# A graph-attention layer on one core: three transposes per unit moved from TensorE to transposing DMAs

## The chip, the cores and the metric

The kernel runs on one core of a Trainium2 chip. The metric is device time in microseconds (us) of one execution; the median of three runs is given. A profiled execution is a fourth one, with its own time. Engines are named as in the profile: PE is TensorE (matmuls), PEld its weight loads, DVE is VectorE, ACT is ScalarE, POOL is GpSimd, and SP is SyncE, which only issues DMAs here.

## The reference

64 graphs of 128 nodes with 256 features each, `x` [64,128,256], and an adjacency `adj` [64,128,128] go through one transformer layer in float32 (8 heads of 32, feed-forward of 1024):

```
normed = layernorm(x, g1, b1)
q, k, v = normed @ Wq + bq, normed @ Wk + bk, normed @ Wv + bv       # split into 8 heads
logits = q k^T / sqrt(32) + (2 adj - 1)
w = softmax(logits) * (0.25 + 0.75 adj);  w = w / max(sum(w), 1e-6)
hidden = x + (w v) @ Wo + bo
h2 = layernorm(hidden, g2, b2)
out = hidden + gelu(h2 @ Wf1 + bf1) @ Wf2 + bf2
```

## The kernel before

The work is cut into 16 units of four graphs. `hid` holds all of x in SBUF and becomes the output in place. To come near float32 with float16 matmuls, each operand is split into a high half (`_hi`, rounded to float16) and a low half (`_lo`, the rest), and each product is made of three matmuls (hi x hi, hi x lo, lo x hi). ACT makes nearly all the high halves, and DVE and POOL the low ones.

A matmul contracts over the 128 partitions, so an operand whose nodes lie on the partitions has to be transposed first. Three operands of a unit are: the input normalised for q, k and v (norm 0), the attention's output (in two pairs of graphs) and the input normalised for the feed-forward (norm 1). Before, each goes the same way. ACT's `normalise` (or DVE's `attended`) leaves it in SBUF in float32 (`nrm`, `att`). PE transposes it by matmuls against an identity into one of three PSUM banks (`flex`), in blocks of 128x128: `norm_transposes` (line 570) eight per norm, `att_transposes` (line 643) four per pair. ACT reads the bank and writes the high half (`norm_hi` line 354, `att_hi` line 382), and DVE subtracts and writes the low half (`norm_lo` line 930, `att_lo` line 971). The results are `nT` and `aT`, which PE reads in `qk_piece`, `val_piece`, `ff1_piece` and `project` (helper line 543). The adjacency is also transposed on PE (line 575), and that stays.

PE's work on a unit is: q and k in four pieces of six matmuls of 512 columns, v in two pieces, rough logits for a row maximum (`rough_logits`), the logits (`logits`, two pairs), the mix of the values (`mix_values`, four graphs), `project` (two pairs), feed-forward 1 in eight pieces of six matmuls of 512 columns (`ff1_piece`), and feed-forward 2 in eight quarters of twelve matmuls of 256 columns (`ff2_piece`, line 669).

Units are pipelined in software. Every engine runs `iteration(i)` for i from 0 to 20 (`LEAD` is 5), in an order written out by hand, the same in every iteration; in one iteration an engine works on up to four units. Between engines there are only semaphores, and an engine that waits for one holds up all that stands behind it in its order. Feed-forward 2 of unit u stands at the turn of one PE iteration to the next, with the second logits and the first mix of a younger unit between its quarters. DVE makes the low halves of feed-forward pieces 6 and 7 (`h_lo_part`, line 979), POOL those of pieces 0 to 5 (line 280).

SP issues the loads of `x` (512 KB a unit) and `adj` (256 KB a unit) and the stores of `out` (256 KB a pair, after `finish` on DVE, line 983), each behind a wait.

Of the kernel before, what the change touches and what calls it, by code (L numbers as in the profile page):

```python
# [14 lines left out]
def gnn_layer(nc, x, adj, Wq, bq, Wk, bk, Wv, bv, Wo, bo, g1, b1, g2, b2, Wf1, bf1, Wf2, bf2, out):  # L15
# [21 lines left out]
    LEAD = 5  # L37
# [9 lines left out]
    with ctx:  # L47
# [38 lines left out]
        nT = [(sb(f"nT_hi{k}", [P, DC, T], F16), sb(f"nT_lo{k}", [P, DC, T], F16)) for k in range(2)]  # L86
# [18 lines left out]
        aT_hi, aT_lo = sb("aT_hi", [P, DC, 2 * N], F16), sb("aT_lo", [P, DC, 2 * N], F16)  # L105
# [42 lines left out]
        norm_T = [sem(f"norm_T{k}") for k in range(2)]  # L148
        norm_T_hi = [sem(f"norm_T_hi{k}") for k in range(2)]
        norm_T_lo = [sem(f"norm_T_lo{k}") for k in range(2)]  # L150
# [8 lines left out]
        att_T, att_T_hi, att_T_lo = sem("att_T"), sem("att_T_hi"), sem("att_T_lo")  # L159
# [16 lines left out]
        def first(u):  # L176
            return isinstance(u, int) and u == 0

# [10 lines left out]
        def _(sp):  # L189
# [7 lines left out]

            def store(u, m):
                w = u * U + 2 * m
                sp.wait_ge(out_ready, u * 2 + m + 1)  # L200
                sp.dma_start(out[bass.ds(w, 2), :, :].rearrange("b p n -> p b n"),
                             hid[:, bass.ds(w, 2), :]).then_inc(stored, 16)
# [6 lines left out]
            load_adj(0)  # L209
# [5 lines left out]
            sp.wait_ge(x_loaded, 16)  # L215
            load_x(1)
# [5 lines left out]
                         allow_slow_non_contiguous=True).then_inc(small_loaded, 16)  # L222
            for row, b in ((bo_row, bo), (bf2_row, bf2)):
                sp.dma_start(row[:, :], b.rearrange("(a n) -> a n", a=1).to_broadcast([P, D])).then_inc(small_loaded, 16)
            sp.dma_start(raw_f1, Wf1.rearrange("(c p) n -> p c n", p=P)).then_inc(w_loaded[4], 16)
            sp.dma_start(raw_f2, Wf2.rearrange("(c p) n -> p c n", p=P)).then_inc(w_loaded[5], 16)

            def iteration(i):
                if live(i - 2) and not first(i - 2):
                    sp.wait_ge(adj_T, i - 2)  # L230
                    load_adj(i - 2)
                if not isinstance(i, int) or i + 2 < UNITS:
                    sp.wait_ge(x_loaded, i * 16 + 32)
                    load_x(i + 2)
                if live(i - 5):
                    store(i - 5, 0)
                if live(i - 5):
                    store(i - 5, 1)
# [5 lines left out]
        def _(pool):  # L244
# [33 lines left out]

            def h_lo_part(u, f):
                pool.tensor_tensor(h_lo[:, f, :], h32[:, f % 4, :], h_hi[:, f, :], ALU.subtract).then_inc(h_lo_pool, 1)  # L280

            def iteration(i):
                if live(i - 5):
                    pool.wait_ge(moments[1], i - 4)
                    inv_std(1, i - 5)
                if live(i - 4):
# [4 lines left out]
                    pool.wait_ge(val_hi, i * 2 - 6)  # L291
                    val_lo_part(i - 4, 1)
                    pool.wait_ge(p_hi_ready, i * 4 - 13)
                    p_lo_part(i - 4, 2)
                    pool.wait_ge(p_hi_ready, i * 4 - 12)
                    p_lo_part(i - 4, 3)
                if live(i - 5):
                    pool.wait_ge(normed[1], i * 2 - 8)
                    add_bias(1, i - 5)
                if live(i - 3):  # L300
                    if first(i - 3):
                        pool.wait_ge(small_loaded, 80)
                    add_bias(0, i - 3)
                if live(i - 5):
                    if first(i - 5):
                        pool.wait_ge(w_made, 6)
                    pool.wait_ge(h_hi_ready, i * 8 - 39)
                    h_lo_part(i - 5, 0)
                    pool.wait_ge(h_hi_ready, i * 8 - 38)
                    h_lo_part(i - 5, 1)  # L310
                    pool.wait_ge(h_hi_ready, i * 8 - 37)
                    h_lo_part(i - 5, 2)
                    pool.wait_ge(h_hi_ready, i * 8 - 36)
                    h_lo_part(i - 5, 3)
                    pool.wait_ge(h_hi_ready, i * 8 - 35)
                    h_lo_part(i - 5, 4)
                    pool.wait_ge(h_hi_ready, i * 8 - 34)
                    h_lo_part(i - 5, 5)
                if live(i - 1):
                    pool.wait_ge(moments[0], i)  # L320
                    past(pool, normed[0], i * 2 - 2)
                    inv_std(0, i - 1)
                if live(i - 3):
                    pool.wait_ge(val_hi, i * 2 - 5)
                    val_lo_part(i - 3, 0)
# [4 lines left out]
        def _(act):  # L330
# [22 lines left out]
            def norm_hi(k, u, c, of):  # L353
                act.activation(nT[k][0][:, c, :], of[:, :], ACT.Copy).then_inc(norm_T_hi[k], 1)
# [26 lines left out]
            def att_hi(u, pr, of):  # L381
                act.activation(aT_hi[:, :, :].rearrange("p c t -> p (c t)"), of[:, :], ACT.Copy).then_inc(att_T_hi, 1)
# [8 lines left out]
            def iteration(i):  # L391
                if live(i - 5):
                    normalise(1, i - 5, 1)
                if live(i - 4):
                    act.wait_ge(p_ready, i * 4 - 14)
                    p_hi_part(i - 4, 1)
                if live(i - 5):
                    act.wait_ge(norm_T[1], i * 2 - 9)
                    norm_hi(1, i - 5, 0, flex[1])
                    act.wait_ge(norm_T[1], i * 2 - 8)  # L400
                    norm_hi(1, i - 5, 1, flex[2])
                if live(i - 2):
                    normalise(0, i - 2, 1)
                if first(i - 3):
                    weight_hi(3, w_qkvo["o"][0], raw[:, 3, :, :], WS)
                if live(i - 4):
                    act.wait_ge(logit_moved, i * 4 - 13)
                    exp_of(i - 4, 2)
                    val_hi_part(i - 4, 1)
                    act.wait_ge(logit_moved, i * 4 - 12)  # L410
                    exp_of(i - 4, 3)
                    table_of(ACT.Gelu)
                if live(i - 3):
                    act.wait_ge(qk, i * 4 - 11)
                    qk_hi_part(i - 3, 0, flex[1])
                if live(i - 4):
                    act.wait_ge(p_ready, i * 4 - 13)
                    p_hi_part(i - 4, 2)
                if live(i - 5):
                    act.wait_ge(ff1_done, i * 8 - 39)  # L420
                    gelu(i - 5, 0, flex[0])
                if live(i - 3):
                    act.wait_ge(qk, i * 4 - 10)
                    qk_hi_part(i - 3, 1, flex[2])
                if live(i - 4):
                    act.wait_ge(p_ready, i * 4 - 12)
                    act.wait_ge(mixed_done, i * 4 - 14)
                    p_hi_part(i - 4, 3)
                if live(i - 3):
                    act.wait_ge(qk, i * 4 - 9)  # L430
                    qk_hi_part(i - 3, 2, flex[1])
                    act.wait_ge(qk, i * 4 - 8)
                    qk_hi_part(i - 3, 3, flex[0])
                if live(i - 5):
                    act.wait_ge(ff1_done, i * 8 - 38)
                    gelu(i - 5, 1, flex[2])
                if live(i - 4):
                    act.wait_ge(att_T, i * 2 - 7)
                    att_hi(i - 4, 0, flex[1])
                if first(i - 5):  # L440
                    weight_hi(5, wf2_hi, raw_f2, WS)
                if live(i - 5):
                    act.wait_ge(gelu_done, i * 8 - 39)
                    h_hi_part(i - 5, 0)
                if first(i - 1):
                    act.wait_ge(gains_set, 1)
                    weight_hi(0, w_qkvo["q"][0], raw[:, 0, :, :], gain_q)
                if live(i - 5):
                    act.wait_ge(ff1_done, i * 8 - 37)
                    gelu(i - 5, 2, flex[0])  # L450
                if live(i - 3):
                    act.wait_ge(adj_T, i - 2)
                    adj_scaled(i - 3, flex[0])
                    act.wait_ge(shift_T, i * 2 - 5)
                    rows_of_shift(i - 3, 0)
                if live(i - 5):
                    act.wait_ge(gelu_done, i * 8 - 38)
                    h_hi_part(i - 5, 1)
                    act.wait_ge(ff1_done, i * 8 - 36)
                    gelu(i - 5, 3, flex[2])  # L460
                    act.wait_ge(gelu_done, i * 8 - 37)
                    h_hi_part(i - 5, 2)
                if live(i - 3):
                    adj_weight(i - 3, flex[0])
# [701 lines left out]
```

## Time and profile before

| | |
|---|---|
| median of three runs | 730.95 us (729.5 to 731.42) |
| the profiled execution: its time | 733.26 us |
| the profiled execution: span of the core | 731.2 us |
| TensorE's mean granted clock over the span | 0.978 |
| instructions | 20756 |

The profile covers the span from the first instruction to the last; 2.06 us of the execution's time lie outside it. Busy shares are means over a stretch. A line number is that of a helper, so that one line (543) stands for q, k, v, projection, mix and feed-forward 1 alike. PE's busy time counts each matmul to its modelled end and so overlaps; the price of a matmul in a stream is the distance from one start to the next.

### The profile page before, as it was taken

How to read it: one execution, taken by the hardware profiler on the slowest of the kernel's cores; microseconds unless marked ns; L12 is line 12 of the kernel's file. 1: busy time of each engine (PE TensorE's matmuls, PEld its weight loads, DVE VectorE, ACT ScalarE, POOL GpSimd, SP SyncE). 2: the span in 40 equal slices, each digit the busy share in tenths (PEclk: the TensorE clock that was granted, in tenths of full speed). 3: DMA queues.
4: the chain of work that ended last, by engine and by line, in shares of the span. 5: the costliest groups of instructions: out<-in, count | busy, mean ns of one | idle time of the engine just before them, and what ended most of it. 6: DMA issues, size and time to landing. Idle time of an engine off the chain costs nothing.

```text
span 731.2 us, 20756 instructions
## 1 busy us (share of the span) xinstructions
PE 683.1 (93%) x8596; PEld 486.4 (67%) x8596; DVE 528.8 (72%) x955; ACT 529.7 (72%) x845; POOL 460.3 (63%) x361
## 2 busy tenths in 40 slices
PE   4688599999999999999999999999999999999996
PEld 3366368676676767667676766767686767767655
DVE  4578989787786868778687877778696877677411
ACT  5265878687786867778686877869686878768661
POOL 3045586767567676756757676666777775757640
PEclk9869899999999999999999999999999999999998
DMA  7501010100101010010101001000001000000000
GB/s 227 158 11 46 1 45 17 50 21 19 43 29 43 14 57 14 14 43 29 43 25 47 14 14 43 29 16 30 17 16 31 17 16 17 30 1 31 2 29 30
DMA packets 31153, 25.24 MB, mean 35 GB/s; under 512 B 3840, under 2 KB 30848, under 8 KB 31104
## 3 DMA queue, kind: packets, MB, share of 16 engines
q1 hardware_dynamic: 30016, 23.48, 10.3%
q10 hardware_dynamic: 1088, 1.05, 0.4%
q8 instruction: 38, 0.62, 0.4%
q14 instruction: 11, 0.09, 0.0%
HBM read 16.13 MB, written 8.39 MB: 34 GB/s over the span
## 4 chain that ended last, share of the span: by engine, by line
PE 79%; DVE 12%; ACT 3%; issue 3%; DMA 2%; SPq 1%; POOL 0%; DVEq 0%; ACTq 0%
PE flex L543 39%; PE flex L669 22%; PE mixed L543 5%; DVE h_lo L979 3%; DVE shift L943 3%; PE logit L621 3%; PE flex L570 3%; DMA hid<-in_x 2%; PE flex L643 2%; PE mixed L636 2%; PE logit L613 1%; DVE v L939 1%; DVE hid L976 1%; PE mixed L531 1%; PE logit L601 1%
## 5 line engine op out<-in xcount | busy, mean ns | idle before, releaser
L277 POOL TENSOR_TENSOR p_lo<-p,p_hi 128x1024 f16<-128x1024 f32 x64 | 148.3, 2327 | 58.1 <-ACT p_hi L379 58.1
L280 POOL TENSOR_TENSOR h_lo<-h,h_hi 128x512 f16<-128x512 f32 x96 | 110.0, 1160 | 74.6 <-ACT h_hi L389 71.1
L669 PE MATMUL flex<-wf_hi,h_hi 128*128 128x256 f16 x512 | 140.6, 275 | 13.2 <-DVE h_lo L979 13.1
L669 PE MATMUL flex<-wf_lo,h_hi 128*128 128x256 f16 x512 | 140.3, 274 | 0.0
L669 PE MATMUL flex<-wf_hi,h_lo 128*128 128x256 f16 x512 | 140.3, 274 | 0.0
L385 ACT ACTIVATE h<-flex,bias_folded 128x512 f32<-128x512 f32 x128 | 87.9, 687 | 60.1 <-PE flex L543 58.3
L543 PE MATMUL flex<-nT_hi,wf_hi 128*128 128x512 f16 x256 | 97.2, 380 | 2.9 <-DVE hid L983 1.6
L543 PE MATMUL flex<-nT_hi,wf_lo 128*128 128x512 f16 x256 | 97.0, 379 | 0.0
L543 PE MATMUL flex<-nT_lo,wf_hi 128*128 128x512 f16 x256 | 97.0, 379 | 0.0
L948 DVE TENSOR_TENSOR e<-logit,adjT 128x1024 f32<-128x1024 f32 x64 | 75.4, 1219 | 26.4 <-PE logit L621 26.4
L272 POOL TENSOR_TENSOR v_lo<-v,v_hi 128x512 f16<-128x512 f32 x32 | 47.7, 1490 | 65.4 <-ACT v_hi L369 65.4
L953 DVE TENSOR_TENSOR p<-e,weight 128x1024 f32<-128x1024 f32 x64 | 78.2, 1223 | 11.1 <-ACT e L376 11.1
L389 ACT ACTIVATE h_hi<-h 128x512 f16<-128x512 f32 x128 | 76.6, 627 | 0.0
L349 ACT ACTIVATE nrm<-hid,offset,rstd 128x256 f32 (+1 forms) x128 | 67.6, 590 | 12.3 <-POOL offset L261 12.3
L379 ACT ACTIVATE p_hi<-p 128x1024 f16<-128x1024 f32 x64 | 67.2, 1049 | 12.2 <-DVE p L953 11.3
L943 DVE TENSOR_REDUCE shift<-logit 128x16 bf16<-128x2048 f32 x32 | 73.0, 2280 | 0.0
L376 ACT ACTIVATE e<-e 128x1024 f32<-128x1024 f32 x64 | 65.4, 1046 | 4.7 <-DVE e L948 4.7
L669 PEld LDWEIGHTS flex<-wf_hi,h_hi 128*128 128x128 f16 x512 | 50.3, 98 | 24.0 <-issue 10.7
L921 DVE BATCH_NORM_STATS2 bn<-hid 128x6 f32 (+1 forms) x128 | 47.4, 413 | 11.3 <-DMA hid<-in_x 11.2
L255 POOL TENSOR_TENSOR minus_mean<-mv,minus_one 128x4 f32<-128x4 f32 x32 | 25.1, 784 | 47.3 <-DVE mv L926 47.3
L669 PEld LDWEIGHTS flex<-wf_hi,h_lo 128*128 128x128 f16 x512 | 50.3, 98 | 6.1
L669 PEld LDWEIGHTS flex<-wf_lo,h_hi 128*128 128x128 f16 x512 | 50.3, 98 | 5.7
(124 smaller groups left out, 1724.5 us busy)
## 6 DMA issues: line engine op xcount, KB each, us to landing
hid<-in_x SPq DMA_DIRECT2D x16, 512.0 KB, 4.5
out<-hid SPq DMA_DIRECT2D x32, 256.0 KB, 2.2
adj_sb<-in_adj SPq DMA_DIRECT2D x16, 256.0 KB, 2.8
h_hi<-in_L_gnn_Wf SPq DMA_DIRECT2D x1, 1024.0 KB, 6.8
h_lo<-in_L_gnn_Wf SPq DMA_DIRECT2D x1, 1024.0 KB, 9.3
h<-in_L_gnn_Wq ACTq DMA_DIRECT2D x1, 256.0 KB, 4.4
h<-in_L_gnn_Wk ACTq DMA_DIRECT2D x1, 256.0 KB, 6.2
h<-in_L_gnn_Wv ACTq DMA_DIRECT2D x1, 256.0 KB, 6.6
```

Of the source, the lines that this page charges most:

```text
L277: pool.tensor_tensor(p_lo[s][:, :], p32[s][:, :], p_hi[s][:, :], ALU.subtract).then_inc(p_lo_ready, 1)
L280: pool.tensor_tensor(h_lo[:, f, :], h32[:, f % 4, :], h_hi[:, f, :], ALU.subtract).then_inc(h_lo_pool, 1)
L349: ins = act.activation(nrm[k][:, j, :], hid[:, bass.ds(u * U + j, 1), :].rearrange("p a n -> p (a n)"), ACT.Identity, bias=offset[k][:, j: ...
L376: act.activation(e32[j][:, :], e32[j][:, :], ACT.Exp, scale=EXP_SCALE).then_inc(exp_ready, 1)
L379: act.activation(p_hi[j % 2][:, :], p32[j % 2][:, :], ACT.Copy).then_inc(p_hi_ready, 1)
L385: act.activation(h32[:, f % 4, :], of[:, :], ACT.Gelu, bias=bias_folded[:, 4 + f:5 + f], scale=1.0 / WS).then_inc(gelu_done, 1)
L389: act.activation(h_hi[:, f, :], h32[:, f % 4, :], ACT.Copy).then_inc(h_hi_ready, 1)
L543: mm = pe.matmul(dst, lhs, rhs, start=(n == 0), stop=(n == len(pairs) - 1))
L669: mm = pe.matmul(dst[:, jj * D:(jj + 1) * D], lhs, rhs, start=(f == 0 and n == 0), stop=(f == FC - 1 and n == 2))
L943: dve.tensor_reduce(shift[:, :].rearrange("p (r x) -> p r x", x=HD)[:, :, 0:2 * DC], logit[:, :].rearrange("p (r s q) -> p r s q", r=HC, q ...
L948: dve.tensor_tensor(e32[j][:, :].rearrange("p (r c q) -> p r c q", r=HC, c=DC), logit_of(j % 2), adjT[:, j, :].unsqueeze(1).unsqueeze(1).t ...
L953: dve.tensor_tensor(p32[j % 2][:, :].rearrange("p (h q) -> p h q", q=P), e32[j][:, :].rearrange("p (h q) -> p h q", q=P), weight[:, j, :]. ...
```

## The change

The three transposes of a unit leave PE. ACT now rounds the float32 operand where it lies, in SBUF, into a high half (`n16`, `a16`), DVE or POOL writes the low half beside it, and SP issues a DMA with `transpose=True` for each half, SBUF to SBUF: 128x1024 float16 (256 KB) for each half of a norm, 128x512 (128 KB) for each half of a pair of the attention's output. That is eight transposing DMAs a unit, 1.5 MB. `nT` now has the layout [partition, graph, chunk, node], so the moving operand of a 512-column matmul is four runs of 128 elements. PE waits for the DMAs' semaphores.

```
+            def norm_T(k, u, part):
+                sp.dma_start(nT[k][part][:, :, :, :].rearrange("p j c t -> p (j c) t"),
+                             n16[k][part][:, :, :].rearrange("p j d -> p (j d)"), transpose=True)\
+                    .then_inc(nT_ready[k][part], 16)
+            def att_T(u, pr, part):
+                sp.dma_start(aT[pr][part][:, :, :, :].rearrange("p j c t -> p (j c) t"),
                             a16[part][:, :, :].rearrange("p j d -> p (j d)"), transpose=True)\
                    .then_inc(aT_ready[part], 16)
-            def norm_hi(k, u, c, of):
-                act.activation(nT[k][0][:, c, :], of[:, :], ACT.Copy).then_inc(norm_T_hi[k], 1)
+            def norm_hi(k, u, half):
+                js = slice(2 * half, 2 * half + 2)
+                act.activation(n16[k][0][:, js, :], nrm[k][:, js, :], ACT.Copy).then_inc(norm_hi_ready[k], 1)
-            def norm_transposes(k, u, c, dst):
-            def att_transposes(u, pr, dst):
```

All the orders are new, and `LEAD` is 7; PE still works on units i-4 to i-7 over four iterations. SP's order in an iteration, where the waits are what holds it:

```
wait out_ready (2nd half of unit i-7);  store(i-7, 1)
wait norm_hi_ready[1]; norm_T(1, i-6, hi);   wait norm_lo_ready[1]; norm_T(1, i-6, lo)
wait att_T_hi; att_T(i-5, 0, hi);            wait att_lo_ready; att_T(i-5, 0, lo)
wait adj_T; load_adj(i-3)
wait att_T_hi; att_T(i-5, 1, hi);            wait att_lo_ready; att_T(i-5, 1, lo)
wait x_loaded; load_x(i)
wait out_ready (1st half of unit i-6);  store(i-6, 0)
wait norm_hi_ready[0], val of unit i-4; norm_T(0, i-3, hi)
wait norm_lo_ready[0], norm_lo_pool[0]; norm_T(0, i-3, lo)
```

Between the wait and the transposing DMA stands a `sp.nop(nofuse=True)`. `nT[0]` exists once, so the norm 0 of a unit can only be transposed after the last `val_piece` of the unit before it. PE's order in an iteration:

```
ff2(i-7) quarter 0; logits(i-5, 1); ff2(i-7) quarters 1 to 5; mix(i-5, 0); ff2(i-7) quarters 6, 7
wait nT_ready[0]; qk(i-4, 0); val(i-4, 0); mix(i-5, 1); qk(i-4, 1 to 3); mix(i-5, 2); rough(i-4, 0)
wait nT_ready[1]; ff1(i-6, 0), ff1(i-6, 1); adjacency transposes; ff1(i-6, 2), ff1(i-6, 3); mix(i-5, 3)
logits(i-4, 0); ff1(i-6, 4 to 6); wait aT_ready; project(i-5, 0); rough(i-4, 1); ff1(i-6, 7)
val(i-4, 1); wait aT_ready; project(i-5, 1)
```

On POOL, `h_lo_part` for pieces 6 and 7 is added (DVE no longer has it), and the second half of norm 0's low half. In the prologue, the loads of units 1 and 2 are issued later in SP's list than before, and the two feed-forward weights (1 MB each) after that of unit 2; the load of unit 3 waits for that of unit 2, and the first transposing DMA stands behind both.

## Rows read from the trace of the kernel before

**Rows 1.** The page: busy time of the engines, and the chain that ended last.
```profile
PE 683.1 (93%) x8596; PEld 486.4 (67%) x8596; DVE 528.8 (72%) x955; ACT 529.7 (72%) x845; POOL 460.3 (63%) x361
PE 79%; DVE 12%; ACT 3%; issue 3%; DMA 2%; SPq 1%; POOL 0%; DVEq 0%; ACTq 0%
```

**Rows 2.** Windows of one iteration each: length, busy time by engine, clock, DMA.
```profile
411.26:453.51 42.25, 41.13 (x535) 29.39 (x535) 32.73 (x59) 32.33 (x54) 28.68 (x22) 1.00 0.10 31
...
494.57:535.63 41.06, 41.05 (x535) 29.37 (x535) 31.88 (x59) 32.33 (x53) 29.18 (x23) 1.00 0.07 21
```

**Rows 3.** The chain in order of time: start, length, what.
```profile
115.52 5.41 PE flex L669 x48
...
504.06 2.64 PE flex L669 x24
506.70 3.88 PE flex L543 x18
...
658.81 5.41 PE flex L669 x48
664.22 0.33 PE logit L613 x16
664.55 0.67 PE logit L621 x48
...
701.98 9.25 PE flex L543 x42
```

**Rows 4.** Waits: who waited for whom, total, times, longest.
```profile
PE flex L669 <- DVE h_lo L979: 13.1, 11, 2.2
...
SPq L201 <- DVE hid L983: 440.1, 32, 32.6
```

**Rows 5.** Timeline of PE in one iteration: start, length, instruction.
```profile
502.24 1.04 PE L570 MATMUL flex<-ident,nrm 128*128 128x128 f32 x8
503.11 0.18 PE L543 MATMUL mixed<-v_hi,p_hi 128*128 128x33 f16 x1
...
503.92 0.27 PE L669 MATMUL flex<-wf_hi,h_hi 128*128 128x256 f16 x1
...
515.54 0.66 PE L643 MATMUL flex<-ident,att 128*128 128x128 f32 x4
...
516.03 0.18 PE L543 MATMUL mixed<-v_hi,p_hi 128*128 128x33 f16 x1
```

**Rows 6.** Groups by form: busy time, mean ns of one, idle time before.
```profile
L280 POOL TENSOR_TENSOR h_lo<-h,h_hi 128x512 f16<-128x512 f32 x96 | 110.0, 1160 | 74.6 <-ACT h_hi L389 71.1 <-DVE wf_lo L886 3.2
...
L389 ACT ACTIVATE h_hi<-h 128x512 f16<-128x512 f32 x128 | 76.6, 627 | 0.0
...
L930 DVE TENSOR_TENSOR nT_lo<-flex,nT_hi 128x512 f16<-128x512 f32 x64 | 42.3, 683 | 5.6 <-ACT nT_hi L354 4.1
...
L354 ACT ACTIVATE nT_hi<-flex 128x512 f16<-128x512 f32 x64 | 34.7, 587 | 14.0 <-PE flex L570 14.0
...
L983 DVE SCALAR_TENSOR_TENSOR hid<-flex,hid 128x512 f32<-128x512 f32 x16 | 11.0, 686 | 16.3 <-PE flex L669 16.3
```

**Rows 7.** One line of the kernel, DVE's low halves from SBUF: min/median/max ns.
```profile
L979 DVE TENSOR_TENSOR h_lo<-h,h_hi x32: 691/1065/1635, 110.9 to 716.3; 128x512 f16<-128x512 f32 x32
```

**Rows 8.** DMA issues: count, KB each, median us from issue to landing.
```profile
hid<-in_x SPq DMA_DIRECT2D x16, 512.0 KB, 4.5
out<-hid SPq DMA_DIRECT2D x32, 256.0 KB, 2.2
...
h_hi<-in_L_gnn_Wf SPq DMA_DIRECT2D x1, 1024.0 KB, 6.8
```

**Rows 9.** Timeline of the first 20 us: SP's issues and PE's first q.
```profile
5.47 0.39 SPq L191 DMA_DIRECT2D hid<-in_x  x1
...
9.44 1.43 SPq L224 DMA_DIRECT2D bo_row<-in_L_gnn_bo  x1
...
17.14 0.58 PE L543 MATMUL flex<-nT_hi,wq_hi 128*128 128x512 f16 x1 [2.06 <-DVE nT_lo L930]
```

More of the change, by code:

```diff
@@ L228, in iteration @@
             def iteration(i):
[L229 to L234, printed above, removed]
-                if live(i - 5):
-                    store(i - 5, 0)
-                if live(i - 5):
-                    store(i - 5, 1)
+                if live(i - 7):
+                    sp.wait_ge(out_ready, i * 2 - 12)
+                    store(i - 7, 1)
@@ L566, in _ @@
             pe.wait_ge(row_picked, 2)
-            def norm_transposes(k, u, c, dst):
-                for j in range(U):
-                    mm = pe.transpose(dst[:, j * P:(j + 1) * P], nrm[k][:, j, c * P:(c + 1) * P], ident[:, :])
-                mm.then_inc(norm_T[k], 1)
             def adj_transposes(u, dst):
@@ new lines, in iteration @@
+                if live(i - 5):
+                    pe.wait_ge(att_ready, i * 4 - 17)
+                    pe.wait_ge(p_lo_ready, i * 4 - 16)
+                    mix_values(i - 5, 3)
+                if live(i - 4):
+                    pe.wait_ge(shift_rows_ready, i * 2 - 7)
+                    logits(i - 4, 0)
+                if live(i - 6):
+                    past(pe, gelu_done, i * 8 - 45)
+                    ff1_piece(i - 6, 4, flex[2])
+                if first(i - 4):
+                    shift_in_ff1_bias()
@@ new lines, in iteration @@
+                if live(i - 4):
+                    pe.wait_ge(logit_moved, i * 4 - 14)
+                    rough_logits(i - 4, 1)
+                if live(i - 6):
+                    past(pe, gelu_done, i * 8 - 41)
+                    ff1_piece(i - 6, 7, flex[0])
+                if first(i - 3):
+                    shift_in_biases()
+                if live(i - 4):
+                    if live(i - 6):
+                        pe.wait_ge(gelu_done, i * 8 - 42)
+                    elif live(i - 4):
+                        pe.wait_ge(weight_ready, i - 3)
+                    val_piece(i - 4, 1, flex[1])
+                    pe.wait_ge(shift_ready, i * 2 - 6)
+                    shift_transposes(i - 4, 1)
@@ L1067, in iteration @@
+                if first(i - 4):
                     dve.wait_ge(bias_made, 1)
@@ L1141, in _ @@
+                if live(i - 7):
+                    dve.wait_ge(ff2_done, i * 2 - 12)
+                    finish(i - 7, 1, flex[0])
+                if first(i - 4):
+                    weight_lo(3, *w_qkvo["o"], raw[:, 3, :, :], WS)
+                if live(i - 5):
+                    dve.wait_ge(recip_ready, i * 4 - 19)
+                    attended(i - 5, 0)
             steady(dve, iteration)
```

961 lines of the change are left out of this document (453 added, 508 removed).

## The prediction

> **What bounds the kernel now.** I read the page first. PE is busy 93% of the span and holds 79% of the chain that ended last, while DVE, ACT and POOL are at 72, 72 and 63% [rows 1]. So a gain must come out of PE's stream, or out of the waits in it. The chain in order of time then shows the stages. The four-quarter block of feed-forward 2 that opens an iteration first starts at 115.52 us, and for the fourteenth unit at 658.81 [rows 3]. The span is thus 115.5 of filling, 13 periods in 543.3, and 72.4 of draining. The windows show two kinds of period: 42.25 and 41.06 us [rows 2], and 8 x 42.25 + 5 x 41.06 gives the 543.3. In the shorter kind PE is busy for 41.05 of 41.06 us at full clock, and its starts follow one another without a gap: there the period is PE's own work. In the longer kind 1.19 us more pass; the waits name who is late: PE for DVE's low halves of feed-forward pieces 6 and 7, 11 times and 13.1 us in all [rows 4].
>
> **What leaves PE.** Prices are from start to next start in PE's timeline: eight transposes of a norm take 503.11 - 502.24 = 0.87 us, four of a pair 516.03 - 515.54 = 0.49 [rows 5]. A unit has two norms and two pairs: 2 x 0.87 + 2 x 0.49 = 2.72 us. The period of PE's own work becomes 41.06 - 2.72 = 38.34. The moving operand in four runs adds no matmul and no column, so I cost it at nothing; no row shows it. The 1.19 us go too: no low half of feed-forward stays on DVE. What is late next there would be POOL's piece 7.
>
> **What goes to the other engines.** ACT rounds from SBUF (627 ns, as `h_hi`) where it rounded from PSUM (587): six of 0.04 = 0.24 us a unit more, on 32.3 [rows 2, 6]. POOL gets two pieces of `h_lo` and half a norm of the same size, 3 x 1.16 = 3.5, and goes from 29.2 to about 32.7. DVE loses two `h_lo` of 1.07 and one of its four norm halves of 0.68; the other three and the two attention halves now read SBUF twice. Such a read took 0.69 at the least and 1.64 at the most [rows 7], against 0.68 from PSUM: 5 x 0 to 1.0 more, so DVE ends between 29 and 34. All three stay under 38.34, but at 76 to 89% of it. I add 0.3 us a period for waits this may leave; bounds are 0 (they waited without cost at 41.06) and 2 (see the rivals).
>
> **What SP now does.** A period has eight transposing DMAs. No row shows one. The nearest are plain transfers: a store of 256 KB lands 2.2 us after its issue, a load of 512 KB after 4.5, one of 1 MB after 6.8 [rows 8], so another 256 KB in the queue costs 2.3 / 2 = 1.15; an issue holds SP for 0.39 to 0.43 when nothing blocks it [rows 9]. What matters is where PE waits, and behind what each DMA stands in SP's order, since SP does one thing at a time; SP's longest waits already are for `finish`, 440 us in 32 stores [rows 4].
>
> Count from the start of feed-forward 2 in PE's new order, with a quarter at 2.64 / 2 = 1.32, six wide matmuls at 3.88 / 3 = 1.29, logits at 0.33 + 0.67 = 1.00 and a mix at 503.92 - 503.11 = 0.81 [rows 3, 5].
>
> Norm 0: the next `qk_piece` is due after eight quarters, one logits and one mix: 8 x 1.32 + 1.00 + 0.81 = 12.4. Its transposing pair is ready to go at the end of the previous iteration, but stands behind `store(i-6, 0)`, which waits for `finish` after the fourth quarter: 4 x 1.32 + 1.00 + 0.69 [rows 3, 6] = 7.0. The store's issue ends at 7.4. High and low half together are 512 KB, 4.5 us, and the store's 256 KB in front of them cost 1.15: they land at 13.1, 0.7 us late. This is the tightest place.
>
> Norm 1: its pair stands behind `store(i-7, 1)`, free 0.69 after the last quarter, at 13.0 or 13.1. It lands at 13.5 + 4.5 + 1.15 = 19.1. `ff1_piece` 0 is due four wide pieces, one `val_piece` (as a quarter), two mixes and a rough later than 12.4: 20.5 and some. Margin 1.4. Attention's second pair: from the fourth mix to the last `project` PE has one logits, four wide pieces, a `project` and a `val_piece`, 8.8 us; the work between (about 1 on DVE, 0.6 on ACT, up to 1.6 on DVE) and 256 KB in all (0.9 of issues, 2.2) take 6.3. Margin 2.5.
>
> So with plain prices one wait of 0.7 us arises. The bounds: from below 0, if the pair moves while the store still waits for its receipt. From above: if each 128x128 block (32 KB) is a transfer of its own with an issue of 0.43, a pair of 16 blocks holds SP for 6.9, and the last lands 2.2 later, at 16.5: 4.1 us late. I take 0.7, nearer to the plain end, because the transfer is one instruction over whole rows of the same number of bytes. The new period is 38.34 + 0.7 + 0.3 = 39.3.
>
> The page "VectorE: DVE Perf Modes" of the Trainium skill (The three transpose paths) speaks against the change: it gives 1309 ns for a 128x128 block in 16 bits through the DMA and 390 through TensorE. The trace has the second at about 0.11 to 0.12 for a float32 block in a stream (0.87 / 8, 0.49 / 4), and nothing for the first. By that figure the 48 blocks of a unit would be an estimated 63 us, and the time about 1065 us, as in the third rival.
>
> **Filling and draining.** First q was at 17.14 [rows 9]. Now the load of unit 1 is issued after the small loads, at about 9.4 (where the first of the rows was issued before) instead of 5.47. It lands at 13.9; the load of unit 2 follows, lands at 18.4; SP then issues unit 3's and the first transposing DMAs, at 19.2, behind 2 MB of weights and 512 KB of x. At 1.15 per 256 KB, with some 2 us of the weights done by then, that queue and the pair need 10 to 11 us: first q at about 29.5, 12 later. In the rest of the filling some 4 us of transposes go and three DMA hops come (attention, norm 1, the next norm 0), each 2 to 3 dearer than PE's transposes: +3 to +5 in all, less what the late start lets weights and biases get ready: together +13, so 128.5 (120 to 136). Draining has two hops of unit 15 on its path (before its last feed-forward 1 at 701.98 [rows 3], and before its last projections): +3 to +4 each, and loses 2.7 of transposes: 76.7 (72 to 81).
>
> **The sum.** 128.5 + 13 x 39.3 + 76.7 = 716.1 of span, 15.1 less than 731.2. With the 2.06 outside it 718.2 against the profiled 733.26. The median of the runs is 2.3 lower than the profiled time, so I predict 716 against 730.95.
>
> **The rivals.**
> 1. PE is the bound throughout: the pairs land in time, and filling costs less. For it: the pair misses by only 0.7, and PE ran without a gap at 41.06 [rows 2]. Against: every DMA is behind a store. 124 + 13 x 38.5 + 75 = 699.5, so 699.
> 2. The other side: transposing DMAs work block by block, the pair of norm 0 takes 9.1 us from its first issue, and PE waits 4.1 us at q in every unit: period 42.6 (38.34 + 4.1 and about half of the 0.3, which the longer wait hides): 128.5 + 553.8 + 76.7, so 759. It decides once the pair with the store's share takes over 5.0 + 2.1 = 7.1 us from 7.4 on, as 13 periods of 40.45 use up the gain. For it: no row shows a transposing DMA as cheap as a copy. Against: nothing else in SP's order would be late.
> 3. SP or the DMA queue becomes the bound of the period: the eight DMAs take longer than 38.3 us. From rows, if each block took a whole landing by itself, 48 x 2.2 = 106 us a unit, 16 x 106, about 1700. Against: a 1 MB transfer of 128 rows took only 6.8 [rows 8]. By the figure of the Trainium skill's page named above it would be an estimated 16 x 63 + 60, about 1065.
> 4. ACT or POOL becomes the bound, or POOL's piece 7 is late for the second quarter of feed-forward 2, with the turn of an iteration about 1 us later: period 40.4, 730.
> 5. The change does not do what it says, because PE's wait merely moves from transposes to semaphores in full: the 2.72 come back as idle time, 731.
>
> **How the numbers follow.** Forecast 0.42, with its own range 704 to 728; first rival 0.15; second 0.23 (732 to 775, as the pair takes 7 to 10 us); third 0.10; fourth 0.08; fifth 0.02. What a measurement can tell from no change is about 0.3%, 2 us. Faster: 0.41 + 0.15 + 0.02 = 0.58. Same: 0.01 + 0.02 + 0.04 + 0.02 = 0.09. Slower: 0.21 + 0.10 + 0.02 = 0.33. The range leaves out the third rival, the top of the second and the best of the first: 694 to 772.
>
> **What would show it.** PE's L570 and L643 gone and L669 no longer waiting for DVE's L979. A steady distance between feed-forward blocks of about 39.3, with PE idle before q (L543 wq) for some 0.7, released by a DMA into `nT`. In SP's queue the issues of `nT` right behind the store of the first pair, at 7.4 after the block's start. First q at 29.5. Issue to landing of a 256 KB transposing DMA: 2 to 5 us confirms the price, over 7 makes the prediction wrong to the slow side. It would also be wrong if ff1 or `project` waited for their DMAs for over 1 us, or if POOL's L280 became PE's releaser.

## The result, and the profile after

The changed kernel takes 733.25 us (median of 18 runs, 730.92 to 734.46) against 730.12 for the kernel before (18 runs, 728.02 to 732.89): a ratio of the means of 1.0036, 95% interval 1.0024 to 1.0048. It is slower by some 0.4%, where 2% faster was forecast. The change did what it says, and 22 us did go; they came back elsewhere.

The page of the changed kernel (busy time, the DMA queue that SP issues to, the chain that ended last, and the DMA issues with the median from issue to landing), against [rows 1, 8]:

```profile
PE 653.0 (89%) x8212; PEld 451.5 (62%) x8212; DVE 541.2 (74%) x923; ACT 534.9 (73%) x845; POOL 497.3 (68%) x409
...
q1 hardware_dynamic: 132416, 48.66, 31.1%
...
PE 65%; DVE 19%; DMA 6%; issue 4%; SPq 3%; POOL 2%; ACT 1%; DVEq 0%; POOLq 0%
...
nT_hi<-n_hi SPq DMA_TRANSPOSE x32, 3.3
nT_lo<-n_lo SPq DMA_TRANSPOSE x32, 3.1
aT_hi<-a_hi SPq DMA_TRANSPOSE x32, 2.4
```

PE does 30 us less, but its share of the chain falls from 79 to 65% and DVE's rises from 12 to 19%: PE now waits more, and most of all for DVE. The DMAs themselves hold 6%.

To see where, both kernels are cut at the same two places: where the first quarter of feed-forward 2 of the first unit starts, and that of the fourteenth. (The forecast cut the kernel before at the second quarter, 2.5 us later; lengths of stages are not touched by that.) Windows of the kernel before, filling, 13 periods, draining:

```profile
0.00:113.05 113.05, 84.14 (x1030) 57.51 (x1030) 81.67 (x162) 69.12 (x107) 53.35 (x54) 0.88 0.26 79
113.05:656.33 543.28, 534.25 (x6944) 381.97 (x6942) 418.29 (x739) 418.34 (x673) 371.85 (x280) 1.00 0.09 27
656.33:731.20 74.87, 64.72 (x627) 46.87 (x624) 28.83 (x56) 42.26 (x67) 35.06 (x28) 0.97 0.07 22
```

The same of the changed kernel, then one of its steady periods and its thirteenth (columns: length, busy time of PE, PEld, DVE, ACT and POOL, granted clock, DMA share, GB/s):

```profile
0.00:124.45 124.45, 82.41 (x982) 54.94 (x983) 87.25 (x166) 74.28 (x116) 61.65 (x62) 0.84 0.39 93
124.45:645.67 521.22, 503.41 (x6632) 350.90 (x6630) 424.58 (x706) 419.98 (x667) 397.11 (x316) 1.00 0.33 69
645.67:731.70 86.03, 67.21 (x602) 45.64 (x599) 29.41 (x52) 40.68 (x64) 38.49 (x32) 0.90 0.17 38
...
246.11:286.76 40.65, 38.88 (x512) 27.01 (x510) 32.70 (x56) 32.64 (x53) 31.03 (x26) 1.00 0.31 71
607.34:645.67 38.33, 38.33 (x512) 27.02 (x510) 30.21 (x47) 29.79 (x47) 28.69 (x20) 1.00 0.30 56
```

Filling +11.4, periods -22.1, draining +11.2: +0.5 us, as the two profiled spans differ (731.7 and 731.2; the medians lie 3.1 apart). The thirteenth period is PE's own work alone, 38.33 us. The first takes 40.34 us, the next six 40.65 to 40.68 (called steady here), the eighth to tenth 40.24 to 40.36, and the last three 39.23, 38.41 and 38.33. In the steady one PE stops three times, by its timeline (the bracket is the idle time before and what ended it). The `shift` in it is the row maximum of one pair of graphs: DVE takes it (line 941) from PE's rough logits, and PE transposes it (line 678) for the logits.

```profile
259.15 0.38 PE L620 MATMUL flex<-nT_hi,wq_hi 128*128 128x512 f16 x1 [0.48 <-DMA nT_lo<-n_lo]
...
271.12 0.23 PE L678 MATMUL logit<-ident_bf,shift 128*128 128x128 bf16 x1 [0.18 <-DVE shift L941]
...
285.16 0.23 PE L678 MATMUL logit<-ident_bf,shift 128*128 128x128 bf16 x1 [1.05 <-DVE shift L941]
```

At the first of them, q, SP's order is what PE waits for. The pair of norm 0 goes out behind the store of a pair of graphs:

```profile
253.77 0.39 SPq L219 DMA_DIRECT2D out<-hid  x1
254.45 1.27 SPq L208 DMA_TRANSPOSE nT_hi<-n_hi  x1
255.93 1.23 SPq L208 DMA_TRANSPOSE nT_lo<-n_lo  x1
```

The bracket counts from the modelled end of the instruction before. From start to start the stops are larger. This table gives, from the same timeline and those of three experiments below, how long after the start of the period's first quarter each piece starts (us):

| period that starts at | q | ff1 | 1st shift | project 0 | 2nd shift | next period |
|---|---|---|---|---|---|---|
| changed, 607.34 (no stop) | 12.44 | 21.01 | 24.04 | 32.47 | 36.93 | 38.33 |
| changed, 246.11 | 13.04 | 21.64 | 25.01 | 33.47 | 39.05 | 40.65 |
| norm 0 first, 243.13 | 12.39 | 21.00 | 24.03 | 32.45 | 38.02 | 39.68 |
| row maximum first, 240.12 | 13.03 | 21.63 | 25.03 | 33.48 | 38.09 | 39.70 |
| all three, 240.42 | 12.39 | 21.03 | 24.06 | 32.48 | 37.09 | 38.70 |

Of the 2.32 us that the changed kernel's steady period loses, 0.60 come at q, 0.34 between ff1 and the first shift, 1.12 between `project` 0 and the second shift and 0.20 behind it. Between q and ff1, and between the first shift and `project`, only 0.03 each.

Why the second shift is late stands in DVE's timeline:

```profile
281.25 0.69 DVE L974 SCALAR_TENSOR_TENSOR hid<-flex,hid 128x512 f32 x1 [1.55 <-PE flex L620]
281.85 0.39 DVE L914 TENSOR_TENSOR tick_out<-quarter 128x1 f32<-128x1 f32 x1
282.17 0.74 DVE L918 BATCH_NORM_STATS2 bn<-hid 128x6 f32 x2
282.83 2.27 DVE L941 TENSOR_REDUCE shift<-logit 128x16 bf16<-128x2048 f32 x1
```

DVE waits for `project` 0 to add the residual, then takes the statistics of a unit that comes two iterations later, and only then the row maximum, which ends at 285.10; PE's shift starts at 285.16. In the last three periods there are no such units left, the statistics fall away, and so does the stop.

The end of the run, all engines' timeline:

```profile
688.24 1.14 ACT L429 ACTIVATE n_hi<-nrm 128x512 f16<-128x512 f32 x2
...
689.03 5.62 SPq L219 DMA_DIRECT2D out<-hid  x2
...
694.75 1.28 SPq L208 DMA_TRANSPOSE nT_hi<-n_hi  x1
...
699.33 0.59 PE L620 MATMUL flex<-nT_hi,wf_hi 128*128 128x512 f16 x1 [5.81 <-issue]
```

The last unit's `n_hi` is ready at 689.38. SP stands at `store(i-7, 1)`, whose `finish` needs PE's last quarter, and issues the pair at 694.75. (The low half was ready at 691.91, also before that.) PE idles 5.8 us, and its first matmul behind that takes 0.59 us. A window of what follows:

```profile
699.30:703.00 3.70, 3.67 (x9) 1.35 (x10) 0.00 (x0) 0.69 (x1) 0.00 (x0) 0.50 0.02 4
```

The granted clock is 0.50 there, the lower of its two levels (1.2 GHz), where it was 1.00 up to the stop (681.27 to 693.50). PE also stopped for 2.46 us at the same place of the unit before, at 664.82.

### The profile page after: what moved, and what is told of

Its sections match the earlier page's. It is cut to its first block, busy times and chain, and to the rows that moved or that the text cites. A ratio compares the mean times of both kernels' runs of the same rounds, so it can differ in the third digit from the quotient of the medians.

```text
span 731.7 us, 20162 instructions
## 1 busy us (share of the span) xinstructions
PE 653.0 (89%) x8212; PEld 451.5 (62%) x8212; DVE 541.2 (74%) x923; ACT 534.9 (73%) x845; POOL 497.3 (68%) x409
## 3 DMA queue, kind: packets, MB, share of 16 engines
q10 hardware_dynamic: 1088, 1.05, 0.4%
## 4 chain that ended last, share of the span: by engine, by line
PE 65%; DVE 19%; DMA 6%; issue 4%; SPq 3%; POOL 2%; ACT 1%; DVEq 0%; POOLq 0%
PE flex L620 34%; PE flex L733 19%; DVE shift L941 8%; PE mixed L620 4%; DVE p L951 4%; DMA nT_lo<-n_lo 3%; PE logit L693 3%; DVE kT L933 2%; SPq L208 2%; PE logit L685 1%; DMA hid<-in_x 1%; DVE bn L918 1%; PE mixed L708 1%; DVE v L937 1%; DMA nT_hi<-n_hi 1%
## 5 line engine op out<-in xcount | busy, mean ns | idle before, releaser
L345 POOL TENSOR_TENSOR h_lo<-h,h_hi 128x512 f16<-128x512 f32 x128 | 151.5, 1191 | 80.3 <-ACT h_hi L464 75.3
L333 POOL TENSOR_TENSOR p_lo<-p,p_hi 128x1024 f16<-128x1024 f32 x64 | 138.8, 2179 | 57.6 <-ACT p_hi L454 57.6
L620 PE MATMUL flex<-nT_hi,wf_hi 128*128 128x512 f16 x256 | 99.6, 389 | 10.4 <-issue 5.8
L951 DVE TENSOR_TENSOR p<-e,weight 128x1024 f32<-128x1024 f32 x64 | 105.3, 1647 | 0.3 <-ACT e L451 0.3
L620 PE MATMUL flex<-nT_lo,wf_hi 128*128 128x512 f16 x256 | 99.1, 387 | 0.0
L946 DVE TENSOR_TENSOR e<-logit,adjT 128x1024 f32<-128x1024 f32 x64 | 77.6, 1214 | 2.5 <-PE logit L693 2.5
L981 DVE SCALAR_TENSOR_TENSOR hid<-flex,hid 128x512 f32<-128x512 f32 (+1 forms) x32 | 22.1, 692 | 69.4 <-PE flex L733 69.4
L423 ACT ACTIVATE nrm<-hid,offset,rstd 128x256 f32<-128x256 f32 (+1 forms) x128 | 67.4, 587 | 5.9 <-POOL offset L317 5.9
L328 POOL TENSOR_TENSOR v_lo<-v,v_hi 128x512 f16<-128x512 f32 x32 | 36.6, 1143 | 40.7 <-ACT v_hi L444 40.7
L620 PE MATMUL mixed<-v_hi,p_hi 128*128 128x33 f16 x512 | 45.6, 178 | 14.3 <-POOL p_lo L333 12.8
```

What stands on the lines that cost most here:

```text
L333: pool.tensor_tensor(p_lo[s][:, :], p32[s][:, :], p_hi[s][:, :], ALU.subtract).then_inc(p_lo_ready, 1)
L423: ins = act.activation(nrm[k][:, j, :], hid[:, bass.ds(u * U + j, 1), :].rearrange("p a n -> p (a n)"), ACT.Identity, bias=offset[k][:, j: ...
L620: mm = pe.matmul(dst, lhs, rhs, start=(n == 0), stop=(n == len(pairs) - 1))
L946: dve.tensor_tensor(e32[j][:, :].rearrange("p (r c q) -> p r c q", r=HC, c=DC), logit_of(j % 2), adjT[:, j, :].unsqueeze(1).unsqueeze(1).t ...
L951: dve.tensor_tensor(p32[j % 2][:, :].rearrange("p (h q) -> p h q", q=P), e32[j][:, :].rearrange("p (h q) -> p h q", q=P), weight[:, j, :]. ...
```

## The experiments

Theory A: the transposes did leave PE, and the order of the work around the new transfers gave the time back, at places that have nothing to do with each other. Theory B: DVE, held up by POOL, is the bound, and a wait that is removed comes back as another. Theory C: the transposing transfers slow the kernel as such. Each run is the changed kernel but for the edit (experiment 6: the kernel before but for the edit); all are compared with the kernel before.

**1. The norm 1 pair ahead of the store.**

```
 def iteration(i):                      # SP
+    wait norm_hi_ready[1]; norm_T(1, i-6, hi); wait norm_lo_ready[1]; norm_T(1, i-6, lo)
     wait out_ready; store(i-7, 1)
-    wait norm_hi_ready[1]; norm_T(1, i-6, hi); wait norm_lo_ready[1]; norm_T(1, i-6, lo)
```

> SyncE issues the two norm 1 transposes of a unit ahead of the store that it waits for in front of them. Theory A (the 2.72 us of transposes per period did leave TensorE and were given back by the order of the work in front of and behind the new transfers): the drain shortens. In the changed kernel the last pair issues at 694.75 and 696.13 though n_hi was ready at 689.4, so the last 1 D -> FC layer would start some 5 us earlier, and the one before it some 4 us earlier; 6 to 10 us off the time, all of it behind 640 us; steady periods stay at 40.65 us. Theory B (VectorE, slowed by GpSimd on the same memory, is the bound, and any reordering only moves a wait): the drain gains no more than 2 us. Theory C (the transposing transfers themselves slow the kernel): 0 us, since they are as many and as long.

722.9 us, 0.9901 (0.988 to 0.9921): 9.9 us less than the changed kernel (1.0036 - 0.9901 = 0.0135 of 730). Its draining, by windows, and the last stop, by PE's timeline:

```profile
646.11:721.80 75.69, 63.61 (x602) 44.81 (x599) 29.39 (x52) 40.54 (x64) 38.46 (x32) 0.95 0.18 43
```

```profile
691.97 0.38 PE L620 MATMUL flex<-nT_hi,wf_hi 128*128 128x512 f16 x1 [1.60 <-issue]
```

86.03 became 75.69, with the steady periods as in the changed kernel; that is A's forecast. 3.6 us of it came in the stage of the last unit but one (35.60 to 32.02), where the stop at ff1 is gone, and 6.7 in that of the last (31.85 to 25.15). There the stop shrank from 5.8 to 1.6 us, and the matmul behind it takes 0.38 us, no longer 0.59: the clock was not lowered here, and that of the draining is 0.95, where it was 0.90.

**2. The norm 0 pair ahead of the store.** PE now waits itself for the sum that the store had waited for.

```
-    wait out_ready; store(i-6, 0)      # SP
     wait norm_hi_ready[0] ...; norm_T(0, i-3, hi); ...; norm_T(0, i-3, lo)
+    wait out_ready; store(i-6, 0)
+    if live(i - 7): pe.wait_ge(out_ready, i * 2 - 13)     # PE, before val_piece(i - 4, 0)
```

> SyncE issues the two norm 0 transposes of the next unit ahead of the store(i-6,0) that stands in front of them; TensorE waits for that half's last sum by itself. Theory A: the waits of the first q matmul for nT_lo in steady periods (0.5 us in five of them) go, and periods that had them get 0.4 to 0.6 us shorter; the row maximum's wait (1.1 us per period) stays, since it lies on VectorE. 2 to 5 us off the time. Theory B: the waits for nT_lo go and the wait for the shift grows by as much; time within 1 us. Theory C: 0 us.

725.19 us, 0.9933 (0.9912 to 0.9954), 7.5 us less, and so more than expected. The stop at q is gone, and with it the one at the first shift (the table): 0.97 us a period, where 0.4 to 0.6 was expected. The first shift was late because q was: with q on time, DVE's fourth weighted product starts just ahead of POOL's addition of a bias row and is not held up by it (the last section has the rows). The wait for the second shift stayed at 1.1 us. B had it grow.

In the eighth to tenth periods, however, the edit gave nothing: they take 40.24 to 40.34, and PE waits in them for DVE's `qT` (0.29 to 0.40), the first shift (0.32) and the second (1.05). In the changed kernel the same waits stand in the ninth and tenth, where q is not late.

**3. The row maximum first.**

```
+    wait rough_done; maximum(i-5, 1)   # DVE, behind residual(i-6, 0)
     wait x_loaded; tick(); stats(0, i-2, 0)
-    wait rough_done; maximum(i-5, 1)
```

> VectorE takes the second row maximum ahead of the statistics of the unit that comes two later (and of the small operation in front of them). Theory A: TensorE's idle time ahead of the second shift transposes (1.05 us per period in the steady stretch) goes, the period drops from 40.65 to 39.5 us in some ten periods, and the time by 9 to 11 us. Theory B: VectorE only moves 0.9 us of work behind the maximum; the period stays within 0.2 us of 40.65 and another TensorE wait for VectorE takes the place. Theory C: the period stays.

721.71 us, 0.9887 (0.9866 to 0.9907), 10.9 us less; the period went from 40.65 to 39.70. DVE's timeline:

```profile
275.27 0.69 DVE L974 SCALAR_TENSOR_TENSOR hid<-flex,hid 128x512 f32 x1 [1.56 <-PE flex L620]
275.87 2.28 DVE L941 TENSOR_REDUCE shift<-logit 128x16 bf16<-128x2048 f32 x1
278.07 0.42 DVE L914 TENSOR_TENSOR tick_out<-quarter 128x1 f32<-128x1 f32 x1
```

**4. Later loads of weights.** In the filling, the loads of both feed-forward weights and of unit 3 go behind the first norm 0 pair.

```
-    load raw_f1; load raw_f2           # SP's prologue; load_x(3) at iteration 3's start
     norm_T(0, 0, hi); norm_T(0, 0, lo)
+    load raw_f1; load raw_f2; load_x(3)
```

> The loads of the two feed-forward weight matrices and of the fourth unit's rows move behind the first pair of norm 0 transposes in SyncE's order. Theory A: nT_hi of the first unit issues when n_hi is there (14.8 us, was 17.28 us with an issue of 3.75 us), nT_lo behind GpSimd's part at 18.1 us (was 21.21 us); TensorE's first q matmul starts at 21 to 22 us (was 26.44 us) and the first matmul of the second feed-forward layer 4 to 5 us before 124.6 us; the time falls by 4 to 5 us. Rival: the fill is bound by weights or by VectorE behind the first q; then the first q comes earlier but the second feed-forward layer starts within 1 us of 124.6 us and the time stays.

734.41 us, 1.0065 (1.0042 to 1.0088): no gain. The rival was right. First q did come at 21.55, but PE stopped again, and ACT's timeline has the reason:

```profile
30.81 0.61 PE L623 MATMUL flex<-nT_hi,wq_hi 128*128 128x512 f16 x1 [4.58 <-DVE qT L936]
```

```profile
24.72 2.19 ACT L417 ACTIVATE wf_hi<-h_hi,gain_f 128x1024 f16<-128x1024 f32 x2 [9.89 <-DMA h_hi<-in_L_gnn_Wf]
```

ACT rounds the first feed-forward weight ahead of its q, and that weight now came later.

**5. The three edits of order together** (1, 2 and 3).

> The three edits of order together: both norm pairs ahead of the stores in front of them, and the second row maximum ahead of the statistics. Theory A (separate waits, each given back by order): the gains add. Alone, norm 1 first took 0.9901, norm 0 first 0.9933 and the row maximum first 0.9887 of the time of before, against 1.0036 for the change as it was made: 9.9, 7.5 and 10.9 us, together 28 us, 704 us; the steady period falls from 40.65 to 38.7 us, near the 38.34 us that TensorE's own work takes in the last periods. Theory B (both edits of the steady period, 39.67 and 39.70 us, shorten the one same loop of VectorE, which then is the bound): the period stays at 39.6 us and the time comes to 711 to 714 us.

705.86 us, 0.9665 (0.9642 to 0.9688): 27.1 us less than the changed kernel, where the three single gains add up to 28.3. In the steady periods the two gains of 0.97 and 0.95 add, so these waits were separate, as A has it, and B is out there. In the eighth to tenth periods they do not: 39.53 to 39.54 us, where the row maximum alone gave 39.53 to 39.55. Windows of a steady period and of the draining:

```profile
629.60:704.90 75.30, 63.20 (x602) 44.48 (x599) 29.42 (x52) 40.55 (x64) 38.47 (x32) 0.95 0.19 43
240.42:279.12 38.70, 38.55 (x513) 27.04 (x511) 30.91 (x57) 32.44 (x53) 31.57 (x26) 1.00 0.35 74
```

**6. The kernel before, with h_lo pieces 6 and 7 on POOL** (the part of the change that has nothing to do with transposes).

```
+    wait h_hi_ready; h_lo_part(i-5, 6); wait h_hi_ready; h_lo_part(i-5, 7)     # POOL
-    the same two on DVE (a tick() in place of the second); PE waits for POOL's count alone
```

> The kernel before, with only the one part of the change that has nothing to do with transposes: pieces 6 and 7 of h_lo go from VectorE to GpSimd, behind piece 5, and the second feed-forward layer waits for GpSimd alone. If the 1.19 us by which eight of the thirteen periods of before exceed 41.06 us is that wait for VectorE, the periods become 41.06 us throughout and the time falls by 8 to 9.5 us (0.988 of before). Rival: GpSimd's two more pieces come later than VectorE's did, so the wait stays under another name: within 0.3% of before.

731.03 us, 1.002 (1.0002 to 1.0037): within 0.3%. The wait for `h_lo` is gone in the steady periods, and another stands in its place; a window, and PE's timeline in the next period:

```profile
236.38:278.23 41.85, 41.28 (x536) 29.35 (x534) 30.88 (x58) 32.21 (x53) 30.44 (x24) 1.00 0.10 31
```

```profile
247.25 1.09 PE L574 MATMUL flex<-ident,nrm 128*128 128x128 f32 x8 [0.56 <-ACT nrm L353]
```

42.25 became 41.85, not 41.06 [rows 2]: behind DVE's low halves, ACT's normalising for PE's transposes was next. The periods that had taken 41.06 became 41.72, but for the last.

**7. Four more transposing transfers a unit**, 128 KB each.

```
+    def more_T(u, n): sp.dma_start(extra, w_qkvo["q"] high half, transpose=True)   # one behind each pair
```

> The changed kernel with four more transposing transfers in every unit (128 KB each, of a weight matrix into a tile that nobody reads), one behind each of the four pairs in SyncE's order: twelve in place of eight. It costs work of nobody but SyncE and the DMA engines. Theory A (the transfers cost 1.2 us of SyncE and engine time that is idle anyway): the steady period stays within 0.3 us of 40.65 and the time within 4 us. Theory C (the transfers slow the kernel, by their engine time or by the memory that they take from the other engines, so that eight of them cost the 2.3 us per period that the change has lost): four more of the smaller size cost 0.8 to 1.2 us per period, 11 to 17 us in all.

732.55 us, 1.0035 (1.002 to 1.005), just what the changed kernel takes; the period is the same to 0.01 us at a DMA share of 0.37. A window and the issues:

```profile
246.22:286.87 40.65, 38.81 (x513) 26.99 (x511) 32.43 (x56) 32.63 (x53) 30.73 (x26) 1.00 0.37 84
```

```profile
extra<-wq_hi SPq DMA_TRANSPOSE x64, 2.6
```

C is out: four more transfers, as transfers, cost nothing that shows here, and with all eight in place experiment 5's steady period is 38.70.

**8. POOL's additions of bias rows later**, behind its p_lo and v_lo parts.

```
-    add_bias(1, i-6); add_bias(0, i-4)          # POOL
     p_lo_part(i-5, 3); val_lo_part(i-4, 0)
+    add_bias(1, i-6); add_bias(0, i-4)
```

> The changed kernel with GpSimd's two additions of bias rows (2.35 and 3.34 us) behind its p_lo and v_lo parts of the same iteration, so that they no longer run beside VectorE's fourth weighted product. In the changed kernel that product took 2.79 us while GpSimd's 2.35 us addition ran, and ended 1.1 us behind it; the other three took 1.2 us. If the two engines keep each other out, its mean falls from 1.65 to some 1.22 us (four per unit). Theory A (the period is set by TensorE's waits for the row maximum and for nT_lo, and VectorE idles between): the period stays within 0.2 us of 40.65 us and the time within 3 us of the change's 732. Theory B (VectorE held up by GpSimd is the bound): the period falls by 1 us or more, the time by 10 us or more.

728.81 us, 0.9976 (0.9959 to 0.9993), 4.4 us less than the changed kernel. The weighted product (DVE, groups by line; the changed kernel's first, then this one's) became faster as expected:

```profile
L951 DVE TENSOR_TENSOR p<-e,weight 128x1024 f32<-128x1024 f32 x64 | 105.3, 1647 | 0.3 <-ACT e L451 0.3
```

```profile
L951 DVE TENSOR_TENSOR p<-e,weight 128x1024 f32<-128x1024 f32 x64 | 82.9, 1297 | 0.2 <-ACT e L451 0.2
```

The steady period fell by 0.23 us only (40.65 to 40.42); q is still late in it, but PE no longer stops at the first shift, and at the second 0.43 us in place of 1.05. In exchange it waits 0.39 us for DVE's move of logits and 0.26 for ACT. 1.4 us less work a unit on DVE is worth little where DVE idles between its waits. In the ninth and tenth periods it is worth more, 0.67 and 0.70 us (40.36 and 40.35 to 39.69 and 39.65): the waits for `qT` and for the first shift are gone there, so in these two B's hold-up was real. And 2.7 us came in the filling (the first feed-forward 2 at 121.75, from 124.45). The total lies a little outside A's 3 us, far from B's 10.

**9. The same on top of the three edits.**

> The three edits of order and, on top of them, GpSimd's two additions of bias rows behind its p_lo and v_lo parts. With the three edits the steady period is 38.7 us and later ones 39.5 us, TensorE's own work 38.3. Theory A: the 0.3 us waits for qT, for the shift and for v in the later periods are what VectorE's long product leaves, so those periods fall to 38.4 to 38.9 us, some 3 us off in all, 703 us. Theory B: 1 us per period cannot be had any more, since TensorE's work is 38.3; at most 5 us. Against both: h_lo comes 2 us later on GpSimd, and the second feed-forward layer waits for it; then the time rises.

710.02 us, 0.9701 (0.967 to 0.9732): 2.6 us slower than the three edits without it, though the two intervals overlap. In the profiles the 13 periods take 4.1 us more (510.19 against 506.13), and the filling 1.2 less. The periods became 39.3 in all but the last, from 38.70 early and 39.54 later. The waits of the later periods did go, but in the periods looked at, early and late, PE now waits 0.38 to 0.42 us for DVE's move of logits, and 0.28 and 0.26 for ACT. The expectation named neither.

**10. The three edits, and half of the fourth:** the first weight's load stays, the second's and that of unit 3 go behind the first pair.

```
     load raw_f1                        # SP's prologue
-    load raw_f2
     norm_T(0, 0, hi); norm_T(0, 0, lo)
+    load_x(3); load raw_f2
```

> The three edits of order and, of the filling, only the half that did not stand in ScalarE's way: the load of the first feed-forward weight stays where it was, and those of the second weight and of the fourth unit's rows move behind the first pair of norm 0 transposes. With both weights moved, ScalarE's rounding of the first weight (24.72 us, after 9.89 us of waiting) stood in front of its q, and PE waited a second time at 30.81. If that was all that ate the earlier first q, q now starts at 21 to 22 us (was 26.24 us) and does not stop at the second piece; the second feed-forward layer first starts 3 to 5 us before 123.47 us and the time comes to 701 to 703 us. Rival: the filling is set by something behind the first q (low weights, the chain through ScalarE and GpSimd before the first mix at 94 us); then it starts within 1 us of 123.5 us and the time stays at 705 to 706 us.

701.08 us, 0.9606 (0.959 to 0.9621), the fastest of all. First q starts at 22.11, PE doesn't stop again at the second piece, and the first feed-forward 2 starts at 119.82 (from 123.47).

## Why the prediction was wrong, step by step

The steps that failed are the "0.3 us a period for waits this may leave", in whose place the steady period has 1.72 us, most of it for DVE's row maximum, and the draining's "+3 to +4 each" for its two hops, which left out the wait behind a store: +11.2 us instead of +4.3.

**What leaves PE: right.** The period of PE's own work was forecast at 38.34; 607.34:645.67 is 38.33. The four runs of the moving operand cost nothing that shows. That the 1.19 us of `h_lo` go as well is true only with the transposes gone (experiment 6).

**The price of a transposing DMA: the right end was taken.** 2.4 to 3.3 us to land, where 2 to 5 was to confirm it. q stops for 0.60 us, against 0.7, at 12.44, against 12.4 as the due point. That it came so close is partly luck: the store went out at 7.66 (253.77 - 246.11), not at 7.0, and each issue, put at 0.39 to 0.43, took 1.19 to 1.28, while the pair landed sooner behind the store than the 4.5 + 1.15 of plain transfers; these errors cancel. With these landings, a stop of 0.60 and experiment 7, the second and third rivals are out. The Trainium skill's page "VectorE: DVE Perf Modes" (The three transpose paths) gives 1309 ns for one block of 128x128, and the prediction read that as a price per block. By it the eight blocks of 256 KB, one after the other, would be an estimated 10.5 us. The trace has 3.1 to 3.3 from issue to landing, so the figure is not what a block costs in a transfer of eight.

**What goes to the other engines, and the two margins: right.** DVE 32.7 us a period (29 to 34 forecast), POOL 31.0 (32.7), ACT 32.6. Neither ff1 nor `project` waits for its DMAs in the steady period.

**The waits: wrong.** 0.3 us with bounds of 0 and 2 was added without naming a place. 2.32 - 0.60 = 1.72 were there. 0.34 of them follow from the late q, through the turn of DVE and POOL; experiment 2 took both off. Another 1.12 stand at the second row maximum: experiment 3 took 0.95 a period off by moving it alone. The 0.20 behind the second shift stay in all three experiments of the table; their cause is open. PE needs 36.93 - 32.47 = 4.46 us from the start of `project` 0 to the second shift. DVE needs 0.69 + 0.39 + 0.74 + 2.27 behind `project`'s end, each overlapping the next a little, 3.85 from the residual's start to the maximum's end (285.10 - 281.25), and 0.98 of that is work that PE does not wait for here (282.83 - 281.85). DVE's busy share, on which the step went, could not show it: what counts is what stands between the last wait and the instruction that PE needs. Over the 13 periods the forecast of 39.3 became 521.22 / 13 = 40.09, so 10.3 us.

**Filling: right in its sum, by misses that cancel.** +13 forecast, +11.4 measured. First q came at 26.44, not at 29.5, since unit 1's load was issued at 6.69 (9.4 in the forecast) and the first transposing DMA at 17.28 (19.2). That is 9.3 later than before, where 12.4 was forecast; the rest of the filling lost 2.1, where the sum left 0.6. Experiment 10 shows that 3.7 of it (123.47 to 119.82) were the second weight's load and unit 3's in front of the first pair.

**Draining: wrong.** +4.3 forecast, +11.2 measured. The step priced two hops of a DMA, and did not put there the store that stands in front of the pair, though it did so for the steady period: in the draining there is no other PE work behind which SP can wait for `finish`. Experiment 1 took 10.3 us of it off (86.03 to 75.69), which leaves +0.8, less than forecast. Not all of it is waiting: PE ran the stage at a mean granted clock of 0.90, with 0.50 behind the stop, and at 0.95 with the stop shortened.

So +11.4 - 22.1 + 11.2 stands where +13 - 32.4 + 4.3 was forecast. The time is that of the fifth rival (731), but not in its way: no period gave the 2.72 us back in full, and 10 of the 11.2 us lost at the end had nothing to do with the periods. Nor does the 731 follow from the prediction's own stages, which with periods of 41.06 give 739. The fourth rival's period of 40.4 is near the mean of 40.09, but PE waited for POOL's `h_lo` only in the draining (4.2 us in all), and the engine that it waited for most, DVE, stood in no rival. With the stores and the row maximum in another order the change is worth 3.4%, and 3.9% with the second weight's load moved. Whether another order would also help the kernel before was not tried, except in experiment 6; its periods exceed PE's own work by 9.5 us in all (8 x 1.19).

## What to carry to other kernels

When work leaves the engine that bounds a loop, list for each of its remaining waits what the releasing engine does between its own last wait and that release; a busy share, here some 80%, did not show it. Do the same for a queue that serves one thing at a time: a transfer that PE waits for must not stand behind a store, whose wait is for PE itself. And price the filling and the draining with that order too: there no other work hides a wait, and here the clock fell behind the longest one. Where two engines keep each other out, as DVE and POOL do here, the order of their starts decides which of them waits: a product that started 0.17 us behind POOL's addition took 3.27 us, one that started just ahead of it 1.22.

## What the runs showed of the hardware

A transposing DMA, SBUF to SBUF, holds SP for about 1.2 us at 128 KB (1.19) and at 256 KB (1.23 to 1.28) alike, where a store of 256 KB, a plain transfer, took 0.38 when nothing blocked it (experiment 1). At the first pair, with two weights of 1 MB and 512 KB of x just issued, it held it for 3.75 and 3.13 us, without the second weight and x for 1.34 and 1.23. SP's timelines, the changed kernel's and experiment 10's:

```profile
17.28 3.75 SPq L208 DMA_TRANSPOSE nT_hi<-n_hi  x1
21.21 3.13 SPq L208 DMA_TRANSPOSE nT_lo<-n_lo  x1
```

```profile
14.93 1.34 SPq L208 DMA_TRANSPOSE nT_hi<-n_hi  x1
18.10 1.23 SPq L208 DMA_TRANSPOSE nT_lo<-n_lo  x1
```

DVE and POOL kept each other out. The changed kernel's timelines of POOL and of DVE:

```profile
263.38 2.35 POOL L323 TENSOR_TENSOR hid<-hid,bf_row 128x1024 f32 x1
265.69 3.34 POOL L323 TENSOR_TENSOR hid<-hid,bo_row 128x1024 f32 x1
```

```profile
264.02 2.79 DVE L951 TENSOR_TENSOR p<-e,weight 128x1024 f32<-128x1024 f32 x1
```

DVE's product, 1.2 us by itself, ends 1.08 us behind POOL's first addition (266.81 against 265.73). POOL's second, 2.35 by itself (experiment 8), ends 2.22 behind the product (269.03 against 266.81). In experiment 2, where q is on time, the product starts first, and now POOL's first addition takes 3.42 and the product 1.22:

```profile
260.40 1.22 DVE L953 TENSOR_TENSOR p<-e,weight 128x1024 f32<-128x1024 f32 x1
```

```profile
260.41 3.42 POOL L323 TENSOR_TENSOR hid<-hid,bf_row 128x1024 f32 x1
```

In the changed kernel's ninth period the product came 0.17 us behind the addition (466.35 and 466.18) and took 3.27. With them apart (experiment 8) the product's mean was 1297 ns instead of 1647. The Trainium skill's page "SBUF — State Buffer" (SBUF: two separate sides) has the two engines share one pair of ports under an exclusive lock, held for a whole instruction, which a DVE operation with two inputs from SBUF takes against a GpSimd operation that reads SBUF. The rows agree.
